# Test features scaled by an operand that ScalarE lays in PSUM, in a correlation kernel on one core

## Chip, cores and metric

The kernel runs on one core of one Trainium2 chip. The metric is the device time of one launch in microseconds (us), from a median of several runs. A profiled execution has a time of its own and a span (first to last instruction), which is a little shorter.

## What is computed

There are 16 sequences. Each has one test feature map and 30 memory feature maps of 256 channels x 484 pixels. Both are divided by their norms over the channels, every test pixel is multiplied with every pixel of every memory map, a softmax with a temperature is taken over the 484 pixels of each map, and labels are averaged with it. From the 30 resulting maps come a mean and a spread after upsampling, and these are joined into the output.

```python
tr = tr / jnp.sqrt(jnp.einsum('bij,bij->bj', tr, tr))[:, None, :]
te = te / jnp.sqrt(jnp.einsum('bij,bij->bj', te, te))[:, None, :]
sim = jnp.einsum('bij,bik->bjk', te, tr)
sim = sim.reshape(nseq, p2, nmem, p2).transpose(2, 0, 1, 3)
p = jax.nn.softmax(softmax_temp * sim, axis=3)
pmt_down = jnp.einsum('mnij,mnj->mni', p, labels_down).reshape(nmem, nseq, wf, hf)
pmt = _bilinear(pmt_down, (wl, hl))
mean = jnp.mean(pmt, axis=0, keepdims=True)
std = jnp.std(pmt, axis=0, ddof=1, keepdims=True)
certainty = jnp.exp(ALPHA / (1.0 + std ** 2) - ALPHA)
return certainty * mean + test_scores
```

## The kernel before

One memory map of one sequence is one slot: 480 slots in all, numbered q. A sequence n is 30 slots, five bodies i of six slots u; I write (i, u) for a slot of a sequence. The loop covers two sequences per turn. Features lie as two chunks of 128 channels x 484 pixels, 968 elements per partition.

Each engine has its own stream, written out by hand, and semaphores tie the streams together. For a memory map, ScalarE squares the raw features (`square`, line 363), GpSimd adds the two chunks (`add`, 458), TensorE sums over channels six maps at a time (`norm`, 714), VectorE takes the inverse root in 11 small steps (`inverse_root`, 568 to 580), SyncE writes the roots to memory and reads them back spread over all partitions (`rkb`, line 240; for the test map `te_rkb`, line 243). GpSimd multiplies the raw features with them (`scale`, 464, three slots ahead of the scores), ScalarE rounds the product to the upper part `hi` (`round_up`, 370, two slots ahead), and VectorE takes the rest `lo` (`take_rest`, 585). TensorE then makes the scores (line 730): for each of four groups of 121 test pixels six matmuls of 484 columns, with test hi x memory hi, test hi x memory lo and test lo x memory hi for both chunks. ScalarE takes the exponential in place in PSUM with its sum (line 382), VectorE multiplies by the labels and sums (`weigh`, 611). Scores use six PSUM banks in turn, so TensorE waits until VectorE has finished the product six groups back (`summed`), and at the first group of a slot until VectorE has made `lo` (`rest`). The seventh bank holds the norms; the eighth holds `line_bank`, the three lines for the upsampling.

The test features of the next sequence are prepared beside this: ScalarE squares them at (1, 0) (`square_test`, 386), the norm is taken with the body's, SyncE sends the root out and spreads it at (2, 2), VectorE multiplies raw features, temperature and root in four pieces of 242 elements at (2, 4) and (2, 5), two per slot (`scale_test`, 592), ScalarE rounds them to `te_hi` at (3, 0) (`round_test`, 390), and GpSimd takes their lower part `te_lo` at (3, 1) (`rest_test`, 474). For the first sequence the same happens once before the loop, and TensorE's first score waits for `te_lo`.

The maps of the sequence before are finished in the same slots: VectorE divides (`finish`, line 625 on, at (0, 1)), transfers bring neighbours together, GpSimd multiplies them (`pair_up`, 481, at (2, 0)), VectorE sums (`sum_up`, 640), TensorE lays the three lines (`lay_lines`, 740, at (2, 2)), ScalarE copies them out (`even`, 395, at (2, 3)), GpSimd weighs them into five map terms and gathers them (494 to 506, at (2, 4) to (3, 0)), VectorE adds one and inverts (`invert`, 645 and 647, at (3, 2)), ScalarE takes the exponential (`certify`, 400). After the loop this is done once more for the last sequence; it is the end of the program.

Operands: the pieces of `scale_test` read two SBUF tensors and one scalar per partition. Step 0 of `inverse_root` (568) reads PSUM and writes SBUF, step 1 (572) reads and writes SBUF. `take_rest` reads two SBUF tensors. `weigh` reads one tensor in PSUM and one in SBUF.

Of the kernel before, what the change touches and what calls it, by code (L numbers as in the profile page):

```python
# [52 lines left out]
MIX = 8  # L53
# [35 lines left out]
def build(nc, x, labels, test_feat, train_feats, temp, c_up, c_along, out):  # L89
    with ExitStack() as ctx:  # L90
# [3 lines left out]
        def sem(name):  # L94
# [65 lines left out]
        means = sb("means", [WL, GX * UPS])  # L160
        inverse = sb("inverse", [WL, HL])
# [7 lines left out]
        line_bank = psum[1][0:WL, 3, 0:3 * HF].rearrange("p (k x) -> p k x", k=3)  # L169
        n_sum, n_y, n_z = (n_bank[:, k * P:k * P + JP] for k in range(3))  # L170
# [9 lines left out]
        te_squared, te_added, te_scaled, te_rounded, te_ready = (  # L180
            sem(k) for k in ("te_squared", "te_added", "te_scaled", "te_rounded", "te_ready"))
# [176 lines left out]
        def _(act):  # L358
# [28 lines left out]

            def round_test(n, par):
                act.wait_ge(te_scaled, n * 2 * CC + 2 * CC)
                act.copy(te_hi[:, par * (CC * PIX):(par + 1) * (CC * PIX)], te_sc.rearrange("p c k -> p (c k)")).then_inc(te_rounded, 1)  # L390
# [6 lines left out]
            def certify(n):  # L397
                act.wait_ge(inverted, n * 2 + 4)
# [6 lines left out]
            for q in range(SQUARE):  # L405
                square(q, q, 1)
            round_test(0, 0)
# [3 lines left out]
            def sequences(guarded):  # L411
                with act.Fori(0, NSEQ // 2) as n2:
                    for s, par, i, u in slots():
# [11 lines left out]
                        if i == 2 and u == 3:  # L425
                            even(n)
                        if i == 3 and u == 0:
# [10 lines left out]
        def _(pool):  # L438
# [5 lines left out]
            pool.memset(lines[:, :, :], 0.0).then_inc(inited, 1)  # L444
            pool.wait_ge(inited, 3)
# [40 lines left out]
            def weigh(n, k):  # L486

                if k == 0:
                    pool.wait_ge(evened, n + 2)
                    pool.wait_ge(inverted, n * 2 + 2)  # L490
# [5 lines left out]
            def gather(n, k):  # L496
# [4 lines left out]
                elif k == 1:  # L501
                    pool.wait_ge(mixed, done + 6)
                    pool.tensor_tensor(spreads[:, :], both[:, :], terms[:, 2, :], ALU.add).then_inc(mixed, 1)
                else:
# [11 lines left out]

            pool.sem_inc(paired, 1)
# [43 lines left out]
        def _(dve):  # L561
            def inverse_root(b, step):
# [3 lines left out]
                if step == 0:  # L566
                    dve.wait_ge(normed, b + 1)
                    dve.tensor_scalar(bits, n_sum.bitcast(I32), 1, None, ALU.arith_shift_right).then_inc(root, 1)
                    return
                dve.wait_ge(root, done)  # L570
                if step == 1:
                    dve.tensor_scalar(bits, bits, -1.0, float(MAGIC), ALU.mult, ALU.add).then_inc(root, 1)  # L572
# [206 lines left out]
```

## Time and profile before

| what | value |
|---|---|
| median of 3 runs | 2770.59 us (2770.45 to 2771.0) |
| the profiled execution | 2770.78 us |
| its span | 2769.0 us |
| mean granted TensorE clock | 0.996 |
| busy: PE, DVE, ACT, POOL | 97%, 89%, 76%, 71% |

PE is TensorE, DVE is VectorE, ACT is ScalarE, POOL is GpSimd, SPq is the queue of SyncE that issues transfers. Busy shares are averages over the whole span; a wait counts for the time of the program where it is TensorE that waits, so the list of waits and the time lines say more than the shares. A matmul's end is modelled and matmuls overlap, so the pace of TensorE is read from one start to the next. Operations that follow one another on an engine with the same shapes may be merged in a time line into one row with xN.

### The profile page before, as it was taken

How to read it: one execution, taken by the hardware profiler on the slowest of the kernel's cores; microseconds unless marked ns; L12 is line 12 of the kernel's file. 1: busy time of each engine (PE TensorE's matmuls, PEld its weight loads, DVE VectorE, ACT ScalarE, POOL GpSimd, SP SyncE). 2: the span in 40 equal slices, each digit the busy share in tenths (PEclk: the TensorE clock that was granted, in tenths of full speed). 3: DMA queues.
4: the chain of work that ended last, by engine and by line, in shares of the span. 5: the costliest groups of instructions: out<-in, count | busy, mean ns of one | idle time of the engine just before them, and what ended most of it. 6: DMA issues, size and time to landing. Idle time of an engine off the chain costs nothing.

```text
span 2769.0 us, 59766 instructions
## 1 busy us (share of the span) xinstructions
PE 2684.9 (97%) x15694; PEld 2204.8 (80%) x15694; DVE 2470.3 (89%) x5463; ACT 2104.3 (76%) x4887; POOL 1963.1 (71%) x1216
## 2 busy tenths in 40 slices
PE   3999999999999999999999999999999999999996
PEld 2888888888888888888888888888888888888885
DVE  3998998999989998899989989899899998999896
ACT  4777777777777777777777777777777777777775
POOL 5676766767677676776767667676776767777675
PEclk9999999999999999999999999999999999999998
DMA  6766667676666766677666676766667676776764
GB/s 224 195 187 195 176 181 211 181 196 178 187 184 179 194 183 198 177 202 196 188 190 180 185 203 182 197 178 188 181 180 193 187 196 177 198 201 186 194 178 129
DMA packets 245972, 520.08 MB, mean 188 GB/s; under 512 B 40808, under 2 KB 175696, under 8 KB 245561
## 3 DMA queue, kind: packets, MB, share of 16 engines
q1 hardware_dynamic: 245561, 515.55, 66.9%
q8 instruction: 143, 2.34, 0.4%
q14 instruction: 268, 2.20, 0.3%
HBM read 511.93 MB, written 3.51 MB: 186 GB/s over the span
## 4 chain that ended last, share of the span: by engine, by line
PE 85%; issue 6%; DVE 4%; POOL 2%; DMA 1%; ACT 1%; DVEq 0%; SPq 0%; POOLq 0%; ACTq 0%
PE banks L730 81%; PE banks L714 4%; DVE te_both L592 2%; POOL tsc_all L464 1%; DVE junk L611 1%; ACT hi_all L370 1%; DMA labd<-lab_down 1%; DMA raw_all<-L_conv_train_labels 0%; DVE lo_all L585 0%; PE banks L740 0%; DVE banks L576 0%; DMA rkb<-rkd 0%; DVE num L611 0%; ACT banks L382 0%; DVEq L609 0%
## 5 line engine op out<-in xcount | busy, mean ns | idle before, releaser
L382 ACT ACTIVATE banks<-banks 121x484 f32<-121x484 f32 x1920 | 1078.8, 562 | 577.0 <-PE banks L730 573.4
L730 PE MATMUL banks<-hi_all,te_hi 128*121 128x484 f32 x3840 | 1478.3, 385 | 34.9 <-POOL te_lo L474 22.5
L730 PE MATMUL banks<-lo_all,te_hi 128*121 128x484 f32 x3840 | 1471.5, 383 | 0.0
L611 DVE CUSTOM_DVE_ANT_0 junk<-banks,labb 121x484 bf16<-121x484 f32 x1920 | 1231.0, 654 | 180.1 <-ACT banks L382 142.1
L458 POOL TENSOR_TENSOR sumsq<-sq_all 128x484 f32<-128x484 f32 x496 | 627.3, 1265 | 759.4 <-ACT sq_all L363 736.2
L730 PE MATMUL banks<-hi_all,te_lo 128*121 128x484 f32 x3840 | 1152.1, 381 | 0.0
L464 POOL TENSOR_TENSOR tsc_all<-raw_all,rkb 128x968 f32<-128x968 f32 x483 | 1141.9, 2364 | 10.1 <-DMA rkb<-rkd 10.1
L585 DVE TENSOR_TENSOR lo_all<-tsc_all,hi_all 128x968 fp32r<-128x968 f32 x482 | 861.6, 1788 | 57.7 <-ACT hi_all L370 53.4
L730 PEld LDWEIGHTS banks<-hi_all,te_hi 128*121 128x121 f32 x3840 | 700.6, 182 | 199.4 <-issue 44.7
L730 PEld LDWEIGHTS banks<-hi_all,te_lo 128*121 128x121 f32 x3840 | 700.9, 183 | 144.6
L730 PEld LDWEIGHTS banks<-lo_all,te_hi 128*121 128x121 f32 x3840 | 701.0, 183 | 139.1
L363 ACT ACTIVATE sq_all<-raw_all 128x968 f32<-128x968 f32 x496 | 497.9, 1004 | 8.6 <-DMA raw_all<-L_conv_train_feats 8.6
L370 ACT CAST hi_all<-tsc_all 128x968 fp32r<-128x968 f32 x482 | 478.3, 992 | 0.0
L382 ACT ACTIVATION_READ_ACCUMULATOR banks<-banks 121x1 f32 x1920 | 364.3, 190 | 0.0
L611 DVE DVE_READ_ACCUMULATOR2_ANT num<- 121x1 f32 x1920 | 155.6, 81 | 0.0
L592 DVE SCALAR_TENSOR_TENSOR te_both<-te_both,tempc,te_rkb 128x242 f32<-128x242 f32 x68 | 102.3, 1544 | 16.1 <-DMA te_rkb<-rkd 16.1
L714 PE MATMUL banks<-sumsq,hots 128*32 128x121 f32 x3280 | 101.9, 270 | 0.0
L714 PEld LDWEIGHTS banks<-sumsq,hots 128*32 128x32 f32 x3280 | 88.8, 112 | 0.0
L574 DVE TENSOR_TENSOR banks<-banks,root_r 128x121 f32<-128x121 f32 x246 | 69.8, 284 | 0.2
L576 DVE SCALAR_TENSOR_TENSOR banks<-banks,root_r 128x121 f32<-128x121 f32 x246 | 69.3, 282 | 0.2
L572 DVE TENSOR_SCALAR root_r<-root_r 128x121 int32<-128x121 int32 x82 | 58.7, 716 | 0.1
L714 PE MATMUL banks<-sumsq,first 128*32 128x121 f32 x656 | 34.4, 282 | 25.0 <-POOL sumsq L458 25.0
(52 smaller groups left out, 557.3 us busy)
## 6 DMA issues: line engine op xcount, KB each, us to landing
raw_all<-L_conv_train_feats SPq DMA_DIRECT2D x500, 484.0 KB, 7.5
rkb<-rkd SPq DMA_DIRECT2D x484, 242.0 KB, 7.4
labb<-labd SPq DMA_DIRECT2D x482, 228.8 KB
te_both<-L_conv_test_feat SPq DMA_DIRECT2D x17, 484.0 KB, 8.3
te_both<-L_conv_train_labels SPq DMA_DIRECT2D x32, 226.9 KB, 9.5
te_rkb<-rkd SPq DMA_DIRECT2D x17, 242.0 KB, 8.0
rkd<-rk_rows SPq DMA_DIRECT2D x256, 2.8 KB
one<-quotd SPq DMA_DIRECT2D x68, 58.6 KB
```

Source lines behind the costliest of these rows:

```text
L363: act.activation(sq[s % 2], raw[s % RAW], ACT.Square).then_inc(squared, 1)
L370: act.copy(hi[s % PART], tsc[s % TSC]).then_inc(rounded, 1)
L382: act.activation(bank, bank, ACT.Exp, accum_out=column(den, par, s, t)).then_inc(exped, 1)
L458: pool.tensor_tensor(sumsq[:, s % SUM, :], sq[s % 2][:, 0, :], sq[s % 2][:, 1, :], ALU.add).then_inc(added, 1)
L464: pool.tensor_tensor(tsc[s % TSC], raw[s % RAW], rkb[s % RK][:, :].rearrange("p (o k) -> p o k", o=1).broadcast_to((P, CC, PIX)), ALU.mult ...
L574: dve.tensor_tensor(n_y, n_sum, root_r[:, :], ALU.mult).then_inc(root, 1)
L576: dve.scalar_tensor_tensor(out=n_z, in0=n_y, scalar=-0.5, in1=root_r[:, :], op0=ALU.mult, op1=ALU.mult).then_inc(root, 1)
L585: dve.tensor_tensor(lo[s % PART], tsc[s % TSC], hi[s % PART].bitcast(F32), ALU.subtract).then_inc(rest, 1)
L592: dve.scalar_tensor_tensor(out=te_sc[:, c, at], in0=te_raw[:, c, at], scalar=tempc[:, 0:1], in1=te_rkb[:, at], op0=ALU.mult, op1=ALU.mult) ...
L611: dve.tensor_tensor_reduce(out=junk[t][:, :], in0=s_bank[(s * JT + t) % BANKS], in1=labb[s % LAB][:, :], scale=1.0, scalar=0.0, op0=ALU.mu ...
L714: mm = pe.matmul(n_bank[32 * g:32 * g + 32, 0:JP], (first6 if test is None else first7)[:, :] if r == 0 else hots[:, 31 - r:63 - r], te_ss ...
L730: mm = pe.matmul(s_bank[(s * JT + t) % BANKS], te_part(te, par, c, t), part[s % PART][:, c, :], start=(k == 0), stop=(k == 5))
```

## The change

The operand with temperature and root, one for both chunks, is made by ScalarE (`heat_test`): it copies `te_rkb` times the temperature into `te_bank`, 484 columns of the eighth PSUM bank, at the end of slot (2, 4), and before the loop once ahead of `round_test`. `scale_test` becomes a plain product of the raw chunk (SBUF) with `te_bank` (PSUM), one of 484 elements per slot in place of two of 242. `lay_lines` on TensorE waits also until the products of its bank's last content are done. Step 0 of `inverse_root` writes to PSUM, and step 1 reads there. The addition of one ahead of the inverse goes from VectorE to GpSimd, as an addition of a tensor of ones behind `spreads`; the counts of the semaphores follow. `rest_test` keeps its place, alone behind the regular pair of GpSimd at (3, 1).

```diff
+        te_bank = psum[1][:, 3, 0:PIX]
...
+            def heat_test(n):
+
+                act.wait_ge(evened, n + 1)
+                act.wait_ge(te_rkb_in, n * 16 + 16)
+                act.wait_ge(const_in, 48)
+                act.activation(te_bank, te_rkb[:, :], ACT.Copy, scale=tempc[:, 0:1]).then_inc(te_heated, 1)
+
             def round_test(n, par):
-                act.wait_ge(te_scaled, n * 2 * CC + 2 * CC)
+                act.wait_ge(te_scaled, n * CC + CC)
...
             for q in range(SQUARE):
                 square(q, q, 1)
+            heat_test(0)
             round_test(0, 0)
...
                         if i == 2 and u == 3:
                             even(n)
+                        if i == 2 and u == 4:
+                            heat_test(n + 1)
...
+            pool.memset(ones[:, :], 1.0).then_inc(inited, 1)
...
                     pool.tensor_tensor(spreads[:, :], both[:, :], terms[:, 2, :], ALU.add).then_inc(mixed, 1)
+                    pool.wait_ge(mixed, done + 7)
+                    pool.tensor_tensor(spreads[:, :], spreads[:, :], ones[:, :], ALU.add).then_inc(mixed, 1)
...
-                    dve.tensor_scalar(bits, n_sum.bitcast(I32), 1, None, ALU.arith_shift_right).then_inc(root, 1)
+                    dve.tensor_scalar(n_y.bitcast(I32), n_sum.bitcast(I32), 1, None, ALU.arith_shift_right).then_inc(root, 1)
...
-                    dve.tensor_scalar(bits, bits, -1.0, float(MAGIC), ALU.mult, ALU.add).then_inc(root, 1)
+                    dve.tensor_scalar(bits, n_y.bitcast(I32), -1.0, float(MAGIC), ALU.mult, ALU.add).then_inc(root, 1)
...
-            def scale_test(n, c, half):
-
-                if c == 0 and half == 0:
-                    dve.wait_ge(te_rkb_in, n * 16 + 16)
-                at = slice(half * (PIX // 2), (half + 1) * (PIX // 2))
-                dve.scalar_tensor_tensor(out=te_sc[:, c, at], in0=te_raw[:, c, at], scalar=tempc[:, 0:1], in1=te_rkb[:, at],
-                                         op0=ALU.mult, op1=ALU.mult).then_inc(te_scaled, 1)
+            def scale_test(n, c):
+
+                if c == 0:
+                    dve.wait_ge(te_heated, n + 1)
+                dve.tensor_tensor(te_sc[:, c, :], te_raw[:, c, :], te_bank, ALU.mult).then_inc(te_scaled, 1)
...
-                dve.tensor_scalar(inverse[:, :], spreads[:, 2:2 + HL], 1.0, None, ALU.add).then_inc(inverted, 1)
-                dve.wait_ge(inverted, n * 2 + 3)
-                dve.reciprocal(inverse[:, :], inverse[:, :]).then_inc(inverted, 1)
+                dve.reciprocal(inverse[:, :], spreads[:, 2:2 + HL]).then_inc(inverted, 1)
...
                         if i == 2 and u >= 4:
-                            scale_test(n + 1, u - 4, 0)
-                            scale_test(n + 1, u - 4, 1)
+                            scale_test(n + 1, u - 4)
...
                 pe.wait_ge(evened, n + 1)
+                pe.wait_ge(te_scaled, n * CC + CC)
```

## Rows read from the trace of the kernel before

**Rows 1.** The page: busy time and share of each engine; the chain by line

```profile
PE 2684.9 (97%) x15694; PEld 2204.8 (80%) x15694; DVE 2470.3 (89%) x5463; ACT 2104.3 (76%) x4887; POOL 1963.1 (71%) x1216
...
PE banks L730 81%; PE banks L714 4%; DVE te_both L592 2%; POOL tsc_all L464 1%; DVE junk L611 1%; ACT hi_all L370 1%; DMA labd<-lab_down 1%; DMA raw_all<-L_conv_train_labels 0%; DVE lo_all L585 0%; PE banks L740 0%; DVE banks L576 0%; DMA rkb<-rkd 0%; DVE num L611 0%; ACT banks L382 0%; DVEq L609 0%
```

**Rows 2.** PE's waits for others: us in total, times, longest

```profile
PE banks L730 <- POOL te_lo L474: 22.5, 1, 22.5
...
PE banks L730 <- DVE num L611: 9.0, 18, 0.6
PE banks L730 <- DVE lo_all L585: 3.0, 16, 0.2
```

**Rows 3.** Time line of PE: start, duration, operation [idle before, releaser]

```profile
1168.67 0.60 PE L730 MATMUL banks<-hi_all,te_lo 128*121 128x484 f32 x2
1169.45 0.47 PE L730 MATMUL banks<-hi_all,te_hi 128*121 128x484 f32 x1 [0.18 <-DVE lo_all L585]
...
1171.52 0.39 PE L730 MATMUL banks<-lo_all,te_hi 128*121 128x484 f32 x1
1171.74 0.59 PE L730 MATMUL banks<-hi_all,te_lo 128*121 128x484 f32 x2
1172.89 0.48 PE L730 MATMUL banks<-hi_all,te_hi 128*121 128x484 f32 x1 [0.55 <-DVE num L611]
```

**Rows 4.** Time line of DVE, same stretch

```profile
1161.83 3.82 DVE L592 SCALAR_TENSOR_TENSOR te_both<-te_both,tempc,te_rkb 128x242 f32<-128x242 f32 x2
...
1170.01 2.24 DVE L592 SCALAR_TENSOR_TENSOR te_both<-te_both,tempc,te_rkb 128x242 f32<-128x242 f32 x2
1172.18 0.65 DVE L611 CUSTOM_DVE_ANT_0 junk<-banks,labb 121x484 bf16<-121x484 f32 x1
```

**Rows 5.** Three DVE lines, whole span: duration in ns min/median/max, first and last start

```profile
L592 DVE SCALAR_TENSOR_TENSOR te_both<-te_both,tempc,te_rkb x68: 465/1556/2505, 42.2 to 2683.8; 128x242 f32<-128x242 f32 x68
...
L611 DVE CUSTOM_DVE_ANT_0 junk<-banks,labb x1920: 593/653/667, 58.6 to 2746.1; 121x484 bf16<-121x484 f32 x192
...
L580 DVE SCALAR_TENSOR_TENSOR root_r<-banks,root_r x164: 272/279/285, 24.0 to 2741.4; 128x121 f32<-128x121 f32 x164
```

**Rows 6.** ACT: time line of the same stretch, then line 386 over the span

```profile
1160.05 0.56 ACT L382 ACTIVATE banks<-banks 121x484 f32<-121x484 f32 x1 [0.49 <-PE banks L730]
...
1172.29 1.00 ACT L390 CAST te_hi<-te_both 128x968 fp32r<-128x968 f32 x1 [2.17 <-DVE te_both L592]
...
L386 ACT ACTIVATE te_both<-te_both x17: 1003/1006/1012, 5.8 to 2615.2; 128x968 f32<-128x968 f32 x17
```

**Rows 7.** Issue of te_rkb in the same sequence; line 243's times to landing

```profile
1137.69 0.44 SPq L243 DMA_DIRECT2D te_rkb<-rkd  x1
...
DMA to landing us min/median/max: 5.2/8.0/8.8
```

**Rows 8.** Lines 464, 474 as rows 5; line 370: busy, mean | idle

```profile
L464 POOL TENSOR_TENSOR tsc_all<-raw_all,rkb x483: 2222/2295/3256, 43.0 to 2742.7; 128x968 f32<-128x968 f32 x161
...
L474 POOL TENSOR_TENSOR te_lo<-te_both,te_hi x17: 3160/3217/3247, 49.8 to 2690.5; 128x968 fp32r<-128x968 f32 x17
...
L370 ACT CAST hi_all<-tsc_all 128x968 fp32r<-128x968 f32 x482 | 478.3, 992 | 0.0
```

**Rows 9.** Time lines of POOL, DVE and PE before the first score

```profile
42.95 6.92 POOL L464 TENSOR_TENSOR tsc_all<-raw_all,rkb 128x968 f32<-128x968 f32 x3 [10.11 <-DMA rkb<-rkd]
...
42.24 5.54 DVE L592 SCALAR_TENSOR_TENSOR te_both<-te_both,tempc,te_rkb 128x242 f32<-128x242 f32 x4 [16.05 <-DMA te_rkb<-rkd]
49.75 4.27 DVE L585 TENSOR_TENSOR lo_all<-tsc_all,hi_all 128x968 fp32r<-128x968 f32 x2 [1.97 <-ACT hi_all L370]
...
53.23 0.75 PE L730 MATMUL banks<-hi_all,te_hi 128*121 128x484 f32 x1 [22.49 <-POOL te_lo L474]
```

**Rows 10.** Time line of the end, POOL and DVE

```profile
2764.11 0.37 POOL L503 TENSOR_TENSOR spreads<-both,terms 88x92 f32<-88x92 f32 x1
...
2764.85 0.20 DVE L645 TENSOR_SCALAR inverse<-spreads 88x88 f32<-88x88 f32 x1 [4.17 <-POOL means L506]
```

More of the change, by code:

```diff
@@ L52 @@
 MAPS_DONE = 160
-MIX = 8
+MIX = 9
 def upsampling():
@@ L160, in build @@
         means = sb("means", [WL, GX * UPS])
+        ones = sb("ones", [WL, GX * UPS])
         inverse = sb("inverse", [WL, HL])
@@ L179, in build @@
             sem(k) for k in ("squared", "added", "normed", "root", "mulled", "rounded", "rest"))
-        te_squared, te_added, te_scaled, te_rounded, te_ready = (
-            sem(k) for k in ("te_squared", "te_added", "te_scaled", "te_rounded", "te_ready"))
+        te_squared, te_added, te_heated, te_scaled, te_rounded, te_ready = (
+            sem(k) for k in ("te_squared", "te_added", "te_heated", "te_scaled", "te_rounded", "te_ready"))
         scored, exped, summed = sem("scored"), sem("exped"), sem("summed")
@@ L397, in certify @@
             def certify(n):
-                act.wait_ge(inverted, n * 2 + 4)
+                act.wait_ge(inverted, n + 2)
                 act.wait_ge(blended, n * 2 + 2)
@@ L489, in weigh @@
                     pool.wait_ge(evened, n + 2)
-                    pool.wait_ge(inverted, n * 2 + 2)
+                    pool.wait_ge(inverted, n + 1)
                     pool.wait_ge(blended, n * 2 + 2)
@@ L515, in finish @@
                 pool.tensor_tensor(blend[:, :], certain[:, :], xin[:, :], ALU.add).then_inc(blended, 1)
+            pool.wait_ge(inited, 13)
             pool.sem_inc(paired, 1)
@@ L644, in invert @@
                 dve.wait_ge(certified, n + 1)
-                dve.tensor_scalar(inverse[:, :], spreads[:, 2:2 + HL], 1.0, None, ALU.add).then_inc(inverted, 1)
-                dve.wait_ge(inverted, n * 2 + 3)
-                dve.reciprocal(inverse[:, :], inverse[:, :]).then_inc(inverted, 1)
+                dve.reciprocal(inverse[:, :], spreads[:, 2:2 + HL]).then_inc(inverted, 1)
             dve.sem_inc(divided, DIVIDED0)
             dve.sem_inc(summed_up, 1)
-            dve.sem_inc(inverted, 2)
+            dve.sem_inc(inverted, 1)
             dve.sem_inc(summed, SUMMED0)
@@ L657, in _ @@
                 inverse_root(0, step)
-            for k in range(2 * CC):
-                scale_test(0, k // 2, k % 2)
+            for c in range(CC):
+                scale_test(0, c)
             for q in range(ROUND):
@@ L663, in _ @@
                 inverse_root(1, step)
-            dve.wait_ge(inited, 12)
+            dve.wait_ge(inited, 13)
             def sequences(guarded):
@@ L744, in _ @@
             pe.wait_ge(const_in, 48)
-            pe.wait_ge(inited, 9)
+            pe.wait_ge(inited, 10)
             norm(0, 0, 0)
```

## The prediction, made before any run of the change

> **What bounds the kernel now.** I read the page's busy shares and its chain first, then the waits of PE, and then the time lines of the engines around each place where PE waits. PE is busy 97% of the span and line 730, the score matmuls, holds 81% of the chain [rows 1], so a change on another engine is worth only the time for which it keeps PE waiting. The list of those waits is short [rows 2]: 22.5 us once for te_lo before the first score, and inside the loop 16 short waits for lo_all and 18 for num, 12 us in all. Sixteen is the number of sequences, so the next step is to find the place in a sequence.
>
> In the sequence that I took, PE starts a matmul every 0.22 us (1171.52 to 1171.74), and two starts are late [rows 3]. The pair that starts at 1168.67 has its second matmul at 1168.89, and the next one starts at 1169.45, 0.56 later: 0.34 us lost, ended by lo_all. The pair at 1171.74 has its second at 1171.96, and the next starts at 1172.89, 0.93 later: 0.71 us lost, ended by num. Together 1.05 us. The waits of 0.18 and 0.55 in these rows are near the means of the list (3.0/16 = 0.19 and 9.0/18 = 0.50), so this sequence stands for all [rows 2, 3]. What made DVE late there is the four pieces of scale_test (line 592): 3.82 us at 1161.83 and 2.24 us at 1170.01, and the product that freed the bank (1172.18) starts right behind the second [rows 4]. A piece has 242 elements and takes 465 ns at best but 1556 ns in the median [rows 5]. So DVE falls 6.06 us behind, and PE loses 1.05 of that; the rest, 5.0 us, is lead that PE has in its six banks and three slots of lo. This is the number on which the forecast rests.
>
> **The change, part by part.** *The product of the test features.* Removed are 6.06 us of DVE work per sequence; added are two multiplications of 484 elements with one operand in PSUM. That form is not in the trace. The nearest row is line 611, also 484 elements with one input in PSUM and one in SBUF: 593 to 667 ns in 1920 cases, never longer; line 580 has the same mixture and 121 elements at 272 to 285 ns [rows 5]. From below 0.28 us (line 580, four times narrower), from above 2.5 us (the longest piece of line 592, if it still waits). I take 0.65 us, line 611's, as it has the same width. Two of them are 1.3 us in two different slots, against a lead of 5.0 us, so neither late start should be left: 1.05 us x 16 sequences = 16.8 us; by the waits of all sequences rather than the one shown (12.0 us, plus 0.16 us for each of 34, since a start is late by 0.16 us more than the idle time shown, less two waits of about 0.5 elsewhere) it is some 16.4. I take 16.6 us. What is late next is nothing in this stretch: the list has no other wait inside the loop that comes once a sequence [rows 2].
>
> *The operand on ScalarE* (heat_test). One pass over 484 elements, SBUF to PSUM. Line 382's pass over 484 elements takes 0.56 us, square_test's over 968 elements 1.01 us; these are the bounds, and I take 0.6 us [rows 6]. ScalarE stands idle 0.49 us for PE before the next exponential [rows 6], so at most 0.1 to 0.5 us of delay is passed on, and square_test itself shows what that costs: it puts 1.0 us into the same queue once a sequence, and no wait of PE comes from it [rows 2, 6]. In return ScalarE's wait of 2.17 us for the features ahead of te_hi goes away [rows 6]. The new wait on ScalarE is for te_rkb; behind it in its queue stand the exponentials, and behind those DVE and PE. The transfer is issued at 1137.69 and lands at most 8.8 us later, 1146.5 [rows 7]; heat_test comes just ahead of the exponential at 1160.05 [rows 6], some 13 us later. Cost 0; without that cover, the excess would count once a sequence, less the 5.0 us of lead. The wait on the even copy is for ScalarE's own previous slot, and PE's new wait in lay_lines is for products finished a sequence before: 0.
>
> *Root and inverse.* Step 1 of the root now reads PSUM and should take line 580's 0.28 us at most [rows 5]; invert loses one DVE operation and GpSimd gains one addition. Inside the loop this is worth 0: none of PE's waits is for them [rows 2]. The larger bound, that they feed the lead, is in the 5.0 us already. GpSimd's addition has the width of line 503's, 0.37 us [rows 10], and lies behind the map terms. rest_test stays in its place.
>
> *The start.* Here the four pieces fall from 5.54 us to about 0.6 + 1.3 = 1.9 us [rows 9], but PE waits for te_lo, and te_lo waits for GpSimd's three scales, which begin when rkb lands (42.95). Those took 6.92 us, near three times the shortest scale, 2.22 [rows 8, 9]. A scale or te_lo lasts up to 3.25 us where a take_rest of DVE (line 585) holds it up, 1.0 us more than the shortest; all 17 te_lo are of that long kind [rows 8]. Before, only one take_rest (49.75) fell into that stretch ahead of te_lo. With the features ready 3.6 us sooner both rounds come sooner too, and both take_rests fall between the scales and te_lo: one more hold of 1.0 us, less the 0.26 us (6.92 - 3 x 2.22) that the pieces cost the scales. So the start becomes later by 0.7 us. Bounds: -1.2 (te_lo 1.0 us shorter, no 0.26) and +1.0 (one more hold, the 0.26 stays); I take +0.7 as the order of the two engines is as in the rows.
>
> *The end.* GpSimd's addition (0.37) and its hand-over stand on the last chain, DVE's addition (0.20 and its hand-over) leaves it [rows 10]: +0.2 us; bounds 0 and +0.5.
>
> **Sum.** -16.6 + 0.7 + 0.2 = -15.7 us. The profiled execution took 2770.78 us, of which 2769.0 are the span; the median of the runs is 2770.59. So 2755.1 against the one, 2754.9 against the other: 2755.0.
>
> **The rivals.** *A: the product still waits for GpSimd.* If the new form is held up as line 592 was, each of the two takes until a GpSimd instruction ends, up to 2.5 us [rows 5], 5.0 us in place of 6.06: just the lead. Then up to 0.3 us per sequence is left, 16 x 0.3 = 4.8 us: 2760. For it: no row has SBUF as first and PSUM as second input. Against: lines 611 and 580 never wait. The Trainium skill, page "SBUF — State Buffer", section "Who interferes with whom", says that a VectorE instruction with at most one SBUF input, outside the two-port modes, does not contend with GpSimd; by that rule the product takes 0.65 us, and lines 611 and 580 agree with it.
>
> *B: the lateness has another cause.* Line 585 and the roots also run in these slots; if they alone used up the lead, the two late starts would stay: 2770.6 + 0.9 = 2771.5, no change. For it: one of the two gaps is ended by line 585. Against: the roots and line 585 run in every body of six slots, and the waits come 16 times, not 80 [rows 2].
>
> *C: GpSimd becomes the bound, and the kernel slower.* With DVE early, more take_rests get ahead of GpSimd's instructions, at 1.0 us each [rows 8]. In slots (2, 5) to (3, 2) GpSimd has its two regular steps, the map terms, the sums, one addition more, and te_lo. If it falls behind far enough, round_up waits for the scale, and PE for lo. Each sequence would then lose what exceeds GpSimd's lead; from 1.0 us per sequence on the gain is gone, and at 2 us it is 2770.6 + 16 x (2.0 - 1.04) + 0.9 = 2787. Two more holds and the addition, 2.4 us in all, would have to meet a lead of no more than 0.4 for that. For it: te_lo is held up in all 17 cases. Against: GpSimd is busy only 71% [rows 1], round_up (line 370) never stood waiting [rows 8], and the 2.17 us that ScalarE no longer waits start GpSimd's next squares sooner. The same section of the Trainium skill says that the shared port pair is an exclusive lock and that the order of issue, not the operation, decides which engine is blocked. By that rule DVE's early take_rests could only move the blocking to GpSimd; the long te_lo of the rows agree that GpSimd can be the loser.
>
> **How the numbers follow.** Forecast 0.80 (2752 to 2758); A 0.08 (2760); B 0.07 (2771); C 0.05 (2787). The range leaves out B and C and takes in the bounds of start and end and A: from 2770.6 - 16.8 - 1.2 - some 1 us of lesser waits = 2751.5 to 2761. A measurement of this kernel tells about 0.2%, 5.5 us, from no change. Faster by more than that: forecast and A, 0.88; within it: B, 0.07; slower: C, 0.05.
>
> **What would show it.** Right: PE's waits for lo_all and num in slots (2, 5) and (3, 0) gone, one sequence 1.05 us shorter; the new product at 0.65 us throughout; ScalarE's te_hi without a wait; the first score some 0.7 us later than 53.23 us [rows 9]; the tail 0.2 us longer. Wrong: a product over 1 us (A), the two late starts still there with DVE early (B), a wait of hi_all for tsc_all or of PE for te_lo inside the loop (C).

## The result, and the profile after

The changed kernel takes 2751.01 us in the median (2749.93 to 2752.3, four runs) against 2770.77 of the kernel before: a ratio of 0.9929, with a 95% interval of 0.9912 to 0.9946. So it is 19.8 us faster, where 15.6 had been forecast; 2751.0 lies half a microsecond below the range of 2751.5 to 2761. The profiled execution took 2751.13 us, of which 2748.9 are the span.

The page of the kernel after: busy time and share of each engine, to be held against [rows 1].

```profile
PE 2675.7 (97%) x15694; PEld 2205.0 (80%) x15694; DVE 2396.9 (87%) x5412; ACT 2113.8 (77%) x4904; POOL 1970.6 (72%) x1234
```

PE still bounds the kernel; DVE has 73 us less to do, and the other engines are within 10 us of where they were.

PE's waits in the kernel after (us in total, times, longest), to be held against [rows 2].

```profile
PE banks L725 <- POOL sumsq L471: 24.8, 2, 18.6
PE banks L741 <- POOL te_lo L487: 23.1, 1, 23.1
PE banks L753 <- DVE gram L654: 17.1, 1, 17.1
PE banks L741 <- DVE num L625: 0.6, 2, 0.3
```

The 16 waits for lo_all are gone and 16 of the 18 for num; what is left of any size stands once in the kernel, at its two ends. The same two places as in [rows 3], in the time line of PE after (start, duration, operation):

```profile
1161.61 0.60 PE L741 MATMUL banks<-hi_all,te_lo 128*121 128x484 f32 x2
1162.05 0.38 PE L741 MATMUL banks<-hi_all,te_hi 128*121 128x484 f32 x1
1162.27 0.38 PE L741 MATMUL banks<-lo_all,te_hi 128*121 128x484 f32 x1
...
1164.25 0.60 PE L741 MATMUL banks<-hi_all,te_lo 128*121 128x484 f32 x2
1164.68 0.38 PE L741 MATMUL banks<-hi_all,te_hi 128*121 128x484 f32 x1
1164.90 0.38 PE L741 MATMUL banks<-lo_all,te_hi 128*121 128x484 f32 x1
```

Every start lies 0.22 us behind the last; none is late. Counted on PE, the two late starts stood at the first and the third group of slot (3, 1); the prediction's (2, 5) and (3, 0) are the slots that DVE was in. The new and changed lines over the span (min/median/max in ns, first and last start), to be held against [rows 5] and [rows 6]:

```profile
L607 DVE TENSOR_TENSOR te_both<-te_both,banks x34: 641/645/658, 42.9 to 2660.0; 128x484 f32<-128x484 f32 x34
...
L395 ACT ACTIVATE banks<-te_rkb,tempc x17: 653/655/667, 42.2 to 2652.6; 128x484 f32<-128x484 f32 x17
```

The product has one duration wherever it stands. ScalarE's line in the list of waits:

```profile
ACT te_hi L399 <- DVE te_both L607: 1.3, 1, 1.3
```

It waits for the scaled features once, before the loop, and no more in it. Now the two ends, POOL, DVE and PE before the first score, as in [rows 9], and POOL's last additions, as in [rows 10]:

```profile
42.82 7.52 POOL L477 TENSOR_TENSOR tsc_all<-raw_all,rkb 128x968 f32<-128x968 f32 x3 [10.18 <-DMA rkb<-rkd]
50.30 3.15 POOL L487 TENSOR_TENSOR te_lo<-te_both,te_hi 128x968 fp32r<-128x968 f32 x1
...
46.12 5.25 DVE L601 TENSOR_TENSOR lo_all<-tsc_all,hi_all 128x968 fp32r<-128x968 f32 x2 [2.03 <-ACT hi_all L372]
...
53.68 0.76 PE L741 MATMUL banks<-hi_all,te_hi 128*121 128x484 f32 x1 [23.14 <-POOL te_lo L487]
...
2744.32 0.37 POOL L518 TENSOR_TENSOR spreads<-spreads,ones 88x92 f32<-88x92 f32 x1
```

**Where the time went**, by PE's starts in the two profiled executions: the first score came 0.45 us later (53.23 to 53.68); from the first score to the last it took 20.77 us less (2690.13 to 2669.36); from the last score to the end of the span 0.22 us more (25.64 to 25.86). The sum is -20.1, as in the spans. Of the 20.77, 19.95 lie at the two late starts and the starts right behind them, 1.25 us in each of 16 sequences. Of the other 0.8, 0.7 lies at the turn of the loop, where the two runs differ by up to 0.3 us either way, and 0.1 in the first slot; no run says why.

### The profile page after: what moved, and what is told of

The parts are those of the page before. It is cut to its first block, busy times and chain, and to the rows that moved or that the text cites. A ratio compares the mean times of both kernels' runs of the same rounds, so it can differ in the third digit from the quotient of the medians.

```text
span 2748.9 us, 59752 instructions
## 1 busy us (share of the span) xinstructions
PE 2675.7 (97%) x15694; PEld 2205.0 (80%) x15694; DVE 2396.9 (87%) x5412; ACT 2113.8 (77%) x4904; POOL 1970.6 (72%) x1234
## 4 chain that ended last, share of the span: by engine, by line
PE 93%; issue 2%; POOL 2%; DMA 1%; DVE 0%; SPq 0%; ACT 0%; POOLq 0%; DVEq 0%; ACTq 0%
PE banks L741 89%; PE banks L725 4%; POOL tsc_all L477 2%; DMA labd<-lab_down 1%; DMA raw_all<-L_conv_train_labels 0%; PE banks L753 0%; DMA rkb<-rkd 0%; POOL terms L507 0%; POOL te_lo L487 0%; SPq L223 0%; ACT hi_all L372 0%; DVE lo_all L601 0%; DVE junk L625 0%; POOL sumsq L471 0%; POOL spreads L516 0%
## 5 line engine op out<-in xcount | busy, mean ns | idle before, releaser
L477 POOL TENSOR_TENSOR tsc_all<-raw_all,rkb 128x968 f32<-128x968 f32 x483 | 1125.0, 2329 | 10.2 <-DMA rkb<-rkd 10.2
L601 DVE TENSOR_TENSOR lo_all<-tsc_all,hi_all 128x968 fp32r<-128x968 f32 x482 | 915.6, 1900 | 79.6 <-ACT hi_all L372 75.2
L507 POOL TENSOR_TENSOR terms<-ways,lines 88x92 f32<-88x92 f32 x85 | 57.2, 694 | 2.3 <-ACT lines L404 2.3
L725 PEld LDWEIGHTS banks<-sumsq,first 128*32 128x32 f32 x656 | 13.0, 108 | 53.1 <-issue 46.5
```

Of the source, the lines that this page charges most:

```text
L477: pool.tensor_tensor(tsc[s % TSC], raw[s % RAW], rkb[s % RK][:, :].rearrange("p (o k) -> p o k", o=1).broadcast_to((P, CC, PIX)), ALU.mult ...
L507: pool.tensor_tensor(phases(terms[:, k, :]), phases(ways[:, k, :]), seen, ALU.mult).then_inc(mixed, 1)
L601: dve.tensor_tensor(lo[s % PART], tsc[s % TSC], hi[s % PART].bitcast(F32), ALU.subtract).then_inc(rest, 1)
L725: mm = pe.matmul(n_bank[32 * g:32 * g + 32, 0:JP], (first6 if test is None else first7)[:, :] if r == 0 else hots[:, 31 - r:63 - r], te_ss ...
```

## Experiments

### Which part of the change does it

*The product alone*: the changed scale_test and heat_test, with the root, the inverse and the additions as they were. *The rest alone*: the kernel before with the root through PSUM, and with the addition on GpSimd.

```
x1_product_only: changed kernel with
-  dve.tensor_scalar(n_y.bitcast(I32), n_sum.bitcast(I32), 1, None, ...)     (root, step 0; step 1 reads n_y)
+  dve.tensor_scalar(bits, n_sum.bitcast(I32), 1, None, ...)
-  pool.tensor_tensor(spreads, spreads, ones, ALU.add); dve.reciprocal(inverse, spreads)
+  dve.tensor_scalar(inverse, spreads, 1.0, None, ALU.add); dve.reciprocal(inverse, inverse)
x2_sides_only: kernel before with these two the other way round
```

> The product with ScalarE's operand in PSUM alone; roots, inverse and GpSimd's additions as before. Theory (VectorE's lag in slots (2, 4) and (2, 5) is the whole cause): PE's two late starts per sequence are gone, 2751 us, perhaps 0.2 us less than the whole change since the last chain keeps its old form. Rival (roots and inverse give a part of the 20 us): 2755 to 2765 us, with late starts left in the loop.

> Roots by way of PSUM and the addition of one on GpSimd alone; the four pieces of the product as before. Theory: all late starts stay, 0.2 us more at the end, 2771 us. Rival (roots and inverse give a part): 2755 to 2766 us.

The product alone took 2750.08 us (ratio 0.9925, 0.9908 to 0.9941); its waits are those of the kernel after. The rest alone took 2771.92 us (1.0005, 0.9995 to 1.0014), and PE's waits in it are those of before:

```profile
PE banks L733 <- DVE num L616: 9.2, 19, 0.6
PE banks L733 <- DVE lo_all L590: 2.9, 16, 0.2
```

So the product is the whole gain, and the root, the inverse and the addition are worth nothing that can be measured.

### Is it PSUM, or the fewer instructions?

*The operand in SBUF*: ScalarE writes it into an SBUF tile instead of the bank. *Four pieces on PSUM*: DVE's old four instructions of 242 elements with the temperature as scalar, with ScalarE's copy of the row in PSUM in place of the row itself.

```
x3_operand_in_sbuf:
-  te_bank = psum[1][:, 3, 0:PIX]
+  te_bank = sb("te_heat", [P, PIX])[:, :]
x4_pieces_on_psum:
-  act.activation(te_bank, te_rkb, ACT.Copy, scale=tempc)
+  act.copy(te_bank, te_rkb)
-  dve.tensor_tensor(te_sc[:, c, :], te_raw[:, c, :], te_bank, ALU.mult)
+  for half in range(2): dve.scalar_tensor_tensor(te_sc[:, c, at], te_raw[:, c, at], tempc, te_bank[:, at], mult, mult)
```

> The whole change, but ScalarE writes its operand to SBUF, so that the two products of 484 elements read two SBUF tensors. Theory (two SBUF inputs wait for GpSimd): a product takes 1.5 to 2.9 us in place of 0.65, 3 to 5.8 us per sequence against a lead of some 5 us, so only a small part of the loss comes back: 2751 to 2759 us. Rival (fewer and simpler instructions are what counts, the place of the operand is not): products of 0.65 us, 2751 us.

> The whole change, but the product stays in four pieces of 242 elements with the temperature as their scalar; ScalarE copies only the root into PSUM. Theory (one SBUF input less, no waiting): a piece takes 0.35 to 0.45 us, 1.6 us per sequence, no late starts, 2751 us. Rival (the number and the kind of instructions count): pieces stay near 1.5 us, late starts stay, 2766 to 2771 us.

2760.45 us with the operand in SBUF (0.9964, 0.995 to 0.9978; 1.5 us above what was expected), 2750.82 with four pieces on PSUM (0.9929, 0.9913 to 0.9946). With the operand in SBUF, DVE's product over the span, and PE's wait:

```profile
L607 DVE TENSOR_TENSOR te_both<-te_both,te_heat x34: 1644/2674/4158, 43.1 to 2669.4; 128x484 f32<-128x484 f32 x34
```

```profile
PE banks L741 <- DVE num L625: 4.8, 17, 0.4
```

The four pieces on PSUM, over the span:

```profile
L609 DVE SCALAR_TENSOR_TENSOR te_both<-te_both,tempc,banks x68: 449/453/467, 43.2 to 2659.9; 128x242 f32<-128x242 f32 x68
```

The piece that took 1556 ns in the median with both inputs in SBUF [rows 5] takes 453 with one of them in PSUM, and never more than 467. The product of 484 takes 645 with one in PSUM, and 1644 to 4158 with both in SBUF. The place of the operand is what counts; one instruction or two makes no difference. At its shortest a piece took 465 with both in SBUF too [rows 5], so what PSUM takes away is waiting. With both in SBUF the two products of a sequence took 1.65 and 4.13 us in the mean, 5.8 together; that exceeds the lead of some 5 us, and one late start per sequence is left, at which PE loses 0.53 us. The Trainium skill, page "SBUF — State Buffer", section "Who interferes with whom", says that a VectorE instruction with at most one SBUF input, outside the two-port modes, does not contend with GpSimd. The runs agree: 645 and 453 ns with one SBUF input, never more than 658 and 467.

### How much lead is there?

Each product repeated four or six times, each waiting for the last.

```
+  for again in range(4):                      (x5_product_6_times: 6)
+      if again: dve.wait_ge(te_scaled, n * (CC * 4) + (c * 4 + again))
       dve.tensor_tensor(te_sc[:, c, :], te_raw[:, c, :], te_bank, ALU.mult)
```

> The whole change, with each product made four times over: 2.7 us in slot (2, 4) and again in (2, 5), 5.3 us per sequence, with nothing held up by GpSimd. Theory (PE loses what VectorE's lag exceeds a lead of some 5.3 us, whatever made the lag): 0 to 0.3 us per sequence, 2751 to 2756 us. Rival (only waiting for GpSimd costs PE time): 2751 us here too; the run with six products tells them apart. Second rival (every us of VectorE's in these slots counts): 4.0 us more per sequence, 2815 us.

> The same with six products in each of the two slots, 4.0 us twice, 8 us per sequence. Theory of the lead: 8.0 - 5.3 = 2.7 us, and 0.1 us for each late start, 45 us in all, 2796 us, with PE's late starts at the end of slot (2, 5) as before the change. Rival (only waiting for GpSimd counts): 2751 us.

2752.9 us with four (0.9937, 0.9918 to 0.9955) and 2815.85 with six (1.0164, 1.0145 to 1.0182). PE's waits in the loop, with four and then with six:

```profile
PE banks L744 <- DVE num L628: 0.4, 2, 0.2
```

```profile
PE banks L744 <- DVE num L628: 41.1, 19, 2.5
```

DVE's products of one sequence, with six:

```profile
1179.52 4.10 DVE L610 TENSOR_TENSOR te_both<-te_both,banks 128x484 f32<-128x484 f32 x6
...
1187.68 4.12 DVE L610 TENSOR_TENSOR te_both<-te_both,banks 128x484 f32<-128x484 f32 x6
```

With six, DVE is held 8.2 us per sequence. The start that waits comes 2.9 us behind the last, where 0.22 is the rhythm, and with the smaller late starts around it PE loses 3.2 us per sequence, so the lead is 8.2 - 3.2 = 5.0 us. With four, DVE is held 5.45 us and PE loses 0.2 (5.25); with the operand in SBUF it was 5.8 and 0.53 (5.25); in the kernel before 6.05 and 1.25 (4.8). So the lead is some 5 us, as the prediction had it. The time with six was 20 us more than expected. Some 12 of these lie in 8 of the 16 sequences, where PE's starts behind the long wait come 0.40 us after the last in place of 0.22 for a while, and 4.5 to 4.8 us are lost in place of 3.2; how such a stretch looks is shown in the next group. Another 6 are the smaller late starts (3.2 for the 2.8 expected), and 1.6 the first score, which came at 55.23.

### What does ScalarE's pass cost if its cover goes?

heat_test's activation repeated, each waiting for the last: four, three and two times, 2.8, 2.1 and 1.4 us in ScalarE's queue, once per sequence, in place of 0.66. The prediction had it that an excess counts less the lead, which is nothing for any of these.

```
+  for again in range(4):                      (y1: 3, y6: 2)
+      if again: act.wait_ge(te_heated, n * 4 + again)
       act.activation(te_bank, te_rkb, ACT.Copy, scale=tempc)
```

> The whole change, with ScalarE's operand made four times over, 2.7 us in its queue at the end of slot (2, 4) in place of 0.66. Theory (ScalarE has 0.5 us idle twice a slot, and VectorE comes to the product 1.7 us after the operand is ready): nothing or little passed on to PE, 2751 to 2753 us. Rival (what stands in ScalarE's queue ahead of the exponentials is passed on): 2.0 us per sequence, 2783 us.

2841.02 us (1.0255, 1.0236 to 1.0273): 90 us more than the changed kernel, and far above both outcomes that had been named. PE's waits in it, then POOL, DVE and PE around the place in one sequence:

```profile
PE banks L744 <- DVE lo_all L604: 59.2, 16, 3.7
```

```profile
1200.36 0.38 POOL L524 TENSOR_TENSOR means<-terms 88x92 f32<-88x92 f32 x1
1200.70 1.23 POOL L474 TENSOR_TENSOR sumsq<-sq_all 128x484 f32<-128x484 f32 x1
1201.89 2.30 POOL L480 TENSOR_TENSOR tsc_all<-raw_all,rkb 128x968 f32<-128x968 f32 x1
1204.15 2.30 POOL L490 TENSOR_TENSOR te_lo<-te_both,te_hi 128x968 fp32r<-128x968 f32 x1
1206.42 1.20 POOL L474 TENSOR_TENSOR sumsq<-sq_all 128x484 f32<-128x484 f32 x1
1207.58 2.21 POOL L480 TENSOR_TENSOR tsc_all<-raw_all,rkb 128x968 f32<-128x968 f32 x1
...
1202.19 8.63 DVE L604 TENSOR_TENSOR lo_all<-tsc_all,hi_all 128x968 fp32r<-128x968 f32 x1
...
1210.95 0.75 PE L744 MATMUL banks<-hi_all,te_hi 128*121 128x484 f32 x1 [3.73 <-DVE lo_all L604]
1211.51 0.61 PE L744 MATMUL banks<-lo_all,te_hi 128*121 128x484 f32 x1
1211.91 0.61 PE L744 MATMUL banks<-hi_all,te_hi 128*121 128x484 f32 x1
```

PE doesn't wait for ScalarE here. DVE's take_rest starts at 1202.19, during a scale, and ends at 1210.82, 1.03 us behind the end of GpSimd's fourth instruction from there (1209.79). GpSimd's own instructions run at their shortest, 2.2 to 2.3 us, te_lo among them. So the subtraction got in neither at 1204.2 nor at the two ends that followed, but when GpSimd had no more to do. In the kernel before, the te_lo that DVE got in ahead of took 3.2 us [rows 8]. PE then stands 3.73 us, and its next starts are 0.40 us apart: the granted clock of the stretch from 1210 to 1216 is 0.72, against 1.00 before it. The stretches (length; busy time of PE, PEld, DVE, ACT, POOL with their instructions; granted clock; DMA share, GB/s):

```profile
1195.00:1205.00 10.00, 10.00 (x47) 8.31 (x46) 9.84 (x19) 9.07 (x21) 9.92 (x9) 1.00 0.71 220
1210.00:1216.00 6.00, 5.04 (x17) 4.21 (x18) 5.75 (x14) 2.14 (x5) 0.59 (x1) 0.72 0.54 129
```

A start each 0.22 us goes with the higher of the clock's two levels, 2.4 GHz, one each 0.40 us with the lower, 1.2 GHz. The slower starts cost 1.2 us more in this sequence (from 1210.95 to 1213.52, 2.57 us for six starts that take 1.32 at 0.22); in each of the 16 sequences 5 to 13 starts are that slow.

**Is it the moment of the request?** In this kernel the subtraction asks 0.30 us behind the start of the scale, in the changed kernel 1.05 us behind it. Three kernels move it: three passes, two passes, and the kernel with the product alone and four passes. A fourth has te_lo a slot later (rest_test at (3, 2)), to take it out of the row of instructions.

> The whole change with ScalarE's operand made three times over (2.0 us). With four it was 2841 us: one take_rest per sequence lasted 8.6 us and ended only when four GpSimd instructions in a row were done. Theory (a cliff: ScalarE's time itself is hidden, and what costs is that this take_rest, 0.3 us after the start of a scale, is passed over until GpSimd has a gap; with three passes it comes some 0.5 us after it): no take_rest over 3.3 us and 2751 to 2753 us. Rival (the price grows with ScalarE's time): 2.7 us per sequence of the 5.6 with four less one third, some 3.7, and 2805 to 2815 us.

> ScalarE's operand made twice (1.35 us in its queue). With one pass 2751 us, with three 2823, with four 2841; in the last two the take_rest of slot (3, 1) came 0.29 to 0.31 us after the start of its scale. Theory (it is the phase of the two engines that costs, and two passes leave that take_rest near the 1.0 us after the scale's start that it has with one): 2751 to 2753 us. Rival (ScalarE's time is passed on): 2775 to 2800 us.

> The product alone, with GpSimd's additions as before the change (one fewer, 0.38 us), and ScalarE's operand made four times. Theory (phase): the scale of (3, 1) starts 0.38 us sooner, the take_rest comes 0.7 us after its start and gets in behind it, 2750 to 2753 us. Rival (2.7 us in ScalarE's queue cost this much whatever GpSimd does): 2835 to 2842 us.

> ScalarE's operand made four times over, and GpSimd takes te_lo one slot later, in (3, 2), so that it no longer follows the scale of (3, 1). Theory (VectorE is passed over as long as GpSimd's instructions follow one another without a gap, whichever they are): the take_rest now waits for scale, add and scale, 6.4 us in place of 8.6, and the time falls to some 2800 us. Rival (te_lo is what passes it over): the take_rest gets in behind the scale, 3.0 us, and 2751 to 2756 us.

2823.13 us (three passes), 2811.84 (two), 2833.41 (product alone, four), 2842.09 (te_lo later). In all of them one take_rest per sequence lasts 8.1 to 8.7 us and passes four instructions of GpSimd, with the request 0.3, 0.4, 0.75 and 0.3 us behind the start of the one that runs, and with te_lo second or fourth in the row. The moment as the cause fell with these, and te_lo with the last. One more pass than the changed kernel has, 0.7 us on ScalarE, costs 61 us.

**The port by itself.** Three kernels of GpSimd's products and VectorE's subtractions of two SBUF tiles alone, which leave out the kernel's work:

```
for rows, size in chain:  pool.tensor_tensor(out[k][0:rows, 0:size], a[0:rows, 0:size], b[0:rows, 0:size], ALU.mult)
...                       dve.tensor_tensor(dve_two, dve_a, dve_b, ALU.subtract)        (at a moment set by a copy ahead)
```

> The kernel's work is left out. 26 trials: GpSimd does five products of 968 elements, one right behind the other, and VectorE comes with a subtraction of two SBUF tensors of 968 elements after a delay that grows by 0.1 us every second trial; in every second trial GpSimd has waits, already met, ahead of its products. Theory (a request in the first 0.3 to 0.4 us of a GpSimd instruction is passed over until GpSimd has a gap): with short delays the subtraction ends behind all five products, 11 us and more, with longer ones behind the first, 3 us or less. Rival (the next in turn always gets the port): never more than 3.4 us.

> The kernel's work is left out. GpSimd runs products one right behind the other: of the sizes that stand in the kernel ahead of the long take_rest, or six of 968 elements. VectorE's first subtraction of two SBUF tensors gets in behind the first product, then come three to five products from PSUM and a copy of varied width, and a second subtraction meets the chain at varied points. Theory (a request that comes some 0.3 us after the start of a GpSimd instruction in the middle of a chain is passed over until the chain ends): in some trials the second subtraction lasts 5 us or more and ends behind the last product; in the others it ends behind the product during which it came. Rival (order of arrival always holds, and the take_rest of 8.6 us waited for something else): no second subtraction over 3.4 us.

> The kernel's work is left out; GpSimd's chains and VectorE's two subtractions as in y5_port_chain, with ten chains that differ in what stands between the first product of 128 rows x 968 and the rest. Theory (a product that doesn't take all 128 rows lets a part of GpSimd run ahead, so that from then on its instructions overlap and the port is never free until it has a gap): the second subtraction lasts to the chain's end behind products of 88, 112, 96 and 64 rows, one or three, short or long, and gets in at once behind products of 128 rows x 92 and in the chain without small ones. Rival (the length counts, not the rows): passed over behind 128 x 92 as well, not behind 88 x 968.

Five products of 128x968 back to back: in all 26 trials, with requests 0.18 to 1.63 us behind the start of the first, the subtraction ends 1.02 us behind the end of that first one, and the second product takes 3.14 us in place of 2.22. In such a chain the port goes in turn, whenever one asks. In the chain of the kernel (968, three of 88 rows x 92, 484, 968, 968, 484, 968) the subtraction is passed over to the end of the chain in all 30 trials, 7.5 to 9.1 us; in a chain of 128-row products alone it never is (18 trials, 3.2 us at most). The third kernel changes the rows of the short products alone. VectorE's subtraction behind three of 88 rows, and behind three of 128 rows, else the same:

```profile
9.80 8.68 DVE L91 TENSOR_TENSOR dve_two<-dve_a,dve_b 128x968 f32<-128x968 f32 x1
...
80.73 3.16 DVE L91 TENSOR_TENSOR dve_two<-dve_a,dve_b 128x968 f32<-128x968 f32 x1
```

Passed over with one product of 88 rows and with three of 64, 88, 96 or 112 (25 trials, 7.0 to 8.7 us, at every moment); in turn with three of 128 (5 trials, 2.2 to 3.2 us). Not all fits so simply: it takes short products, for behind one product of 88 rows x 968 the subtraction gets in in turn (5 trials, 1.2 to 2.1 us); and a further product of 88x92 later in the chain lets it in one or two products behind that (4.7 to 5.7 us). Why is open.

**Back in the kernel, two ways to take it away**, both with four passes on ScalarE: the map terms, sums and their tiles over 128 rows in place of 88; and one wait of GpSimd for its own last product of 88 rows.

```
y9_heat_4_all_rows:
-  ways, lines, terms, both, spreads, means, ones = sb(..., [WL, ...])
+  ways, lines, terms, both, spreads, means, ones = sb(..., [P, ...])
y10_heat_4_wait, in gather(n, 2):
   pool.tensor_tensor(means, terms[:, 3, :], terms[:, 4, :], ALU.add).then_inc(mixed, 1)
+  pool.wait_ge(mixed, done + 9)
```

> ScalarE's operand made four times as in x6_heat_4_times (2841 us), and the map terms and their sums on GpSimd over all 128 rows in place of 88. Theory of the rows: no take_rest over 3.4 us and 2750 to 2756 us. Rival (ScalarE's time or the phase): the take_rest of 8.6 us stays, 2835 to 2845 us.

> The kernel with ScalarE's pass over the operand four times, and one line more: behind the blocked sum of the ways (means, 88 rows) GpSimd waits until that product is complete before it goes on to the next addition. The wait ends some 1.2 us before VectorE's subtraction asks for the port, so it opens no gap at that moment; it can only clear a state that the products of 88 rows leave behind. Theory (the short products leave something in GpSimd that lasts until it next stands still): the subtraction gets in in turn, 3.3 us at most in place of 8.6, PE's 16 waits for lo go, 2747 to 2753 us. Rival 1 (the rows of a chain count whether or not GpSimd stood still in between): 8.6 us as before, 2841. Rival 2 (it is the wait's length that counts, and this one is too short): between the two, with some of the 16 subtractions passed over. The Trainium skill, page "GPSIMD Engine Reference", section "Instruction dispatch", says that each of GpSimd's cores serves 16 partitions and starts its share of the next instruction as soon as its own share of the last is done, and that only a wait on completion holds them together; by that rule the theory's outcome follows.

2748.98 us over all rows (0.9923, 0.9894 to 0.9952), 2749.68 with the wait (0.9925, 0.9902 to 0.9947), against 2841.02 without. GpSimd and DVE in the kernel over all rows:

```profile
1166.35 2.32 POOL L480 TENSOR_TENSOR tsc_all<-raw_all,rkb 128x968 f32<-128x968 f32 x1
...
1166.65 3.04 DVE L604 TENSOR_TENSOR lo_all<-tsc_all,hi_all 128x968 fp32r<-128x968 f32 x1
```

The request comes 0.30 us behind the start of the scale, as with four passes over 88 rows, and GpSimd has not stood still ahead of it either; but the subtraction gets in behind that scale. GpSimd and DVE in the kernel with the wait:

```profile
1165.67 0.38 POOL L524 TENSOR_TENSOR means<-terms 88x92 f32<-88x92 f32 x1
1166.27 1.22 POOL L474 TENSOR_TENSOR sumsq<-sq_all 128x484 f32<-128x484 f32 x1 [0.22 <-POOL means L524]
1167.45 2.31 POOL L480 TENSOR_TENSOR tsc_all<-raw_all,rkb 128x968 f32<-128x968 f32 x1
1169.72 3.22 POOL L490 TENSOR_TENSOR te_lo<-te_both,te_hi 128x968 fp32r<-128x968 f32 x1
...
1167.50 3.28 DVE L605 TENSOR_TENSOR lo_all<-tsc_all,hi_all 128x968 fp32r<-128x968 f32 x1
```

The standstill of 0.22 us is over at 1166.27, and DVE asks at 1167.50; it gets in at 1169.76, and te_lo is the one that is held up. So the wait opens no gap for the request: what the 88-row products leave behind is gone after it. The same ScalarE time, 2 us longer than in the changed kernel, then costs nothing. What the excess of ScalarE's queue had cost was the passing over alone.

Why the changed kernel is spared, with the same products in the same order, is not settled, but one difference stands out in the records. There the addition behind the last 88-row product starts 0.08 to 0.11 us after the end of ScalarE's square that it waits for, and 0.08 is the shortest such interval of all 496 additions, so GpSimd has waited for that square to the last moment, or nearly so; in the kernel with the product alone it visibly stands 0.4 us there, and in the kernel before 2.4 us. With two passes the interval is 0.71 us or more, with four 1.8: the square is long done. By the run with the added wait, a standstill at this place is what spares the subtraction; that ScalarE's lateness makes one in the changed kernel was not shown by a run of its own.

### A version that beats both

te_lo ahead of the scales that the first score doesn't need, in the changed kernel and in the one with the product alone:

```
-  for q in range(SCALE): scale(q, q, 1)
-  rest_test(0, 0)
+  scale(0, 0, 1)
+  rest_test(0, 0)
+  for q in range(1, SCALE): scale(q, q, 1)
```

> The whole change, and before the loop GpSimd takes the lower part of the test features right behind the first scale, ahead of the second and third. Theory (PE's first score waits for te_lo, which stands behind two scales and is held up by a take_rest): te_lo starts at 45.2 in place of 50.3 and takes 2.2 us, the first score waits for the first lo and starts at 48.5 in place of 53.7, 2746 us. Rival (the second and third scale, now later, delay the first slots by as much): first score early, but the first slots wait for lo, 2751 us.

> The product with ScalarE's operand in PSUM alone (roots, inverse and GpSimd's additions as before the change), and te_lo ahead of the second and third scale before the loop. If both gains add up: 2750.1 - 4.1 = 2746 us, the first score at 48.8 us.

2746.94 us (0.9916, 0.9902 to 0.9929; 2746.05 to 2748.55) and 2746.82 (0.9917, 0.9904 to 0.9931; 2746.37 to 2747.27), against 2751.01 of the changed kernel. The intervals of the ratios overlap, so the trace has to show the gain. The first of them, POOL and PE:

```profile
45.44 2.22 POOL L487 TENSOR_TENSOR te_lo<-te_both,te_hi 128x968 fp32r<-128x968 f32 x1
...
48.81 0.75 PE L742 MATMUL banks<-hi_all,te_hi 128*121 128x484 f32 x1 [18.12 <-DVE lo_all L602]
```

The first score comes 4.9 us sooner (53.68 to 48.81), and the span is 4.2 shorter. Together with the wait or the full rows, which would take the danger of the last group away, it was not tried.

## Why the prediction was wrong in its size and right in its place

- **The bound and the place** were right: the two late starts per sequence came from line 592 and went with it, and nothing else in the loop was late next [rows 2, 3].
- **The product** at 0.65 us was right (0.645, 34 of 34 between 641 and 658 ns); so the choice of line 611 over the other bounds held [rows 5]. ScalarE's pass took 0.655 for 0.6.
- **The size of a late start was the step that failed**: 1.05 us per sequence were 1.25. I counted the start that waited and went on from there at 0.22 us. But the start behind it is late as well. PE and its weight load in the kernel before, at both places:

```profile
1169.77 0.38 PE L730 MATMUL banks<-lo_all,te_hi 128*121 128x484 f32 x1
...
1173.21 0.38 PE L730 MATMUL banks<-lo_all,te_hi 128*121 128x484 f32 x1
```

```profile
1169.44 0.18 PEld L730 LDWEIGHTS banks<-hi_all,te_hi 128*121 128x121 f32 x1 [0.58 <-issue]
1169.55 0.18 PEld L730 LDWEIGHTS banks<-lo_all,te_hi 128*121 128x121 f32 x1
...
1172.89 0.18 PEld L730 LDWEIGHTS banks<-hi_all,te_hi 128*121 128x121 f32 x1 [0.96 <-DVE num L611]
1172.99 0.18 PEld L730 LDWEIGHTS banks<-lo_all,te_hi 128*121 128x121 f32 x1
```

  The late starts are 1169.45 and 1172.89 [rows 3], and the next ones 1169.77 and 1173.21, 0.32 behind them, not 0.22. The weights of the waiting matmul are loaded when the wait ends (1172.89), where in a run of matmuls they are loaded beside the one before. So each late start costs 0.10 us more: 2 x 0.10 x 16 = 3.2 us, of a miss of 4.0 us. With it the term is 1.25 x 16 = 20.0, and 19.95 was measured there. The estimate from the list of all waits (16.4) left out the same 0.10 for each wait, and so did the lower end of the range: with 20.0 for 16.8 it is 2748.3, and the measured time lies inside. What is left of the miss is the 0.8 at the turn of the loop and in the first slot, of which the prediction had nothing, and 0.25 at the start.
- **The start** was right in sign and mechanism (both take_rests come between the scales and te_lo: 7.52 us of scales for 6.92, and te_lo held up at 3.15), 0.45 for 0.7. **The end** was 0.22 for 0.2.
- **The root and the inverse** were worth 0, as said; the rest-alone run shows it by itself.
- **The lead of 5.0 us** was borne out by the repeated products (5.0 and 5.25) and by the operand in SBUF (5.25). The prediction's own working, with the late starts at their true size, gives 6.05 - 1.25 = 4.8.
- **A price that was wrong without moving the time**: that without its cover ScalarE's excess would count less the lead. 0.7 us more in its queue cost 61 us. Neither ScalarE's idle time nor the early landing of te_rkb, which I had named, decides it; GpSimd's short products and its waits behind them do.
- **Rivals.** A fell: no product waits for GpSimd; with the operand in SBUF its mechanism came true. That its 2760 was met (2760.45) is partly luck: 0.53 us per sequence were left, not 0.3, on a base 4 us lower. B fell: nothing else made DVE late. C fell in the changed kernel, but its mechanism, GpSimd and DVE on one port to the harm of PE, is the one that a little more ScalarE time sets off; only it isn't GpSimd that falls behind, but DVE.

## What to carry to other kernels

Where VectorE reads two SBUF tiles beside a busy GpSimd, give it one of them in PSUM: the same product went from 1.6 to 4.2 us down to 0.645. Price a late start of PE by the starts on both sides of it, up to where the rhythm is back, not by the idle time shown. And where GpSimd runs short instructions on part of the rows ahead of long ones, and VectorE needs two SBUF inputs beside them, let them cover all 128 or let it wait for them once: 92 us and 91 us here, in a kernel whose only edit was 2 us more on ScalarE.

## What the runs showed of the hardware

- **A subtraction of VectorE can be passed over.** Behind short GpSimd products (92 columns) of 64, 88, 96 or 112 rows it waited until GpSimd had nothing left, 7.0 to 9.1 us; behind those of 128 rows it got in at the end of the one that ran, 3.2 us at most. The Trainium skill, page "SBUF — State Buffer", section "Who interferes with whom", says that the shared port pair is an exclusive lock and that the order of issue decides who blocks. The chains of 128 rows agree (1.02 us behind the first product, 26 of 26); behind short products on part of the rows the measurement differs, and it decides: the loser waits for more than one instruction.
- **Why rows and a wait may matter.** The Trainium skill, page "GPSIMD Engine Reference", section "Instruction dispatch", says that each of GpSimd's cores serves its own 16 partitions and starts its share of the next instruction as soon as its share of the last is done, and that completion holds back only what waits on it. By that rule cores without rows would run ahead, and the port would not fall free between two instructions until a wait. The run over 128 rows and the one with the wait agree; but no run here shows single cores, and the chain with a product of 88x968 does not follow from it, so the cause is argued and not shown.
- **PE after a long wait**: after 3.73 us of standing, five starts 0.40 us apart in place of 0.22 (granted clock 0.72 in that stretch). After a wait of 2.5 us, with six products, such a stretch follows in 8 of 16 sequences; after waits of 0.2 to 0.6 us in the kernel before there is none [rows 3].
